# Grouping the value products of an attention stage: one visit of two key blocks instead of two visits of one

**Profiler page.** How to read it: one execution, slowest core, us unless ns; L and a number is a source line. 1 busy time by engine, 2 the same in 40 slices (tenths; PEclk the granted TensorE clock), 3 DMA queues, 4 the chain that set the end, 5 groups by cost and what they waited for, 6 DMA issues and landing times. The chain is left out here.

```text
span 1195.3 us, 28244 instructions
## 1 busy us (share of the span) xinstructions
PE 1111.9 (93%) x8552; PEld 613.9 (51%) x8553; DVE 816.0 (68%) x1418; ACT 698.9 (58%) x1574; POOL 383.1 (32%) x391
## 2 busy tenths in 40 slices
PE   4998898999999999999999999999998789989997
PEld 2664554333343444444443443443343488879996
DVE  4744337777877777887787787787785276666765
ACT  2555452666766766766667667667668434534442
POOL 4644331112422432442442441341443232121111
PEclk9999998899999999999999999999999889999999
DMA  4699973675585595596586586676721665576662
GB/s 145 225 245 327 310 286 155 110 164 116 108 174 121 108 184 116 100 171 141 94 158 134 113 147 120 141 141 112 157 62 49 218 230 187 197 237 238 223 240 93
DMA packets 98408, 197.15 MB, mean 165 GB/s; under 512 B 18397, under 2 KB 59039, under 8 KB 92192
## 3 DMA queue, kind: packets, MB, share of 16 engines
q1 hardware_dynamic: 94928, 187.77, 63.3%
q0 software_dynamic: 3408, 8.46, 2.0%
HBM read 136.71 MB, written 55.13 MB: 160 GB/s over the span
## 5 line engine op out<-in xcount | busy, mean ns | idle before, releaser
L128 DVE TENSOR_REDUCE nm<-psA 128x1 f32<-128x640 f32 x500 | 501.3, 1020 | 150.8 <-PE psA L123 141.8
L1144 ACT ACTIVATE wide<-psS 128x512 f32<-128x512 f32 (+1 forms) x896 | 448.2, 577 | 191.7 <-PE psS L1190 189.7
L1190 PE MATMUL psS<-W 104*128 104x512 bf16 (+3 forms) x1024 | 286.0, 344 | 12.8 <-ACT wide L1144 11.0
L1202 PE MATMUL psO<-wide,W 128*32 128x512 f32 (+3 forms) x2048 | 225.4, 524 | 2.8 <-POOL wide L1021 2.8
L121 PE MATMUL psA<-W 96*128 96x512 bf16 x500 | 193.0, 386 | 7.9 <-DVE nm L128 5.3
L1021 POOL TENSOR_SCALAR_AFFINE_SELECT wide<-wide 128x512 f32<-128x512 f32 x128 | 78.2, 635 | 376.5 <-ACT wide L1144 376.5
L1190 PEld LDWEIGHTS psS<-W 104*128 104x128 bf16 x1024 | 79.1, 97 | 223.0 <-ACT wide L1144 178.9
L1507 ACT ACTIVATE wide<-fH,b1T 128x128 f32<-128x128 f32 x312 | 89.0, 368 | 115.9 <-PE fH L1636 113.5
L122 PE MATMUL psA<-W 96*128 96x128 bf16 x500 | 150.3, 301 | 0.0
L1636 PE MATMUL fH<-hh,W 128*128 128x128 bf16 x1872 | 121.9, 224 | 1.5 <-DVE hh L1549 1.5
L1636 PEld LDWEIGHTS fH<-hh,W 128*128 128x128 bf16 x1872 | 115.2, 100 | 5.1 <-issue 3.1
(11 more groups left out here) (201 smaller groups left out, 1107.4 us busy)
## 6 DMA issues: line engine op xcount, KB each, us to landing
W<-w_split SPq DMA_DIRECT2D x39, 1024.0 KB
W<-qk_parts SPq DMA_DIRECT2D x192, 128.0 KB, 5.2
qk_parts<-part SPq DMA_DIRECT2D x16, 1152.0 KB, 6.0
v_quads<-vs SPq DMA_DIRECT2D x8, 2048.0 KB, 9.6
W<-v_quads SPq DMA_DIRECT2D x32, 512.0 KB, 7.2
stage<-in_L_ffn_w_dram SPq DMA_DIRECT2D x32, 512.0 KB, 4.4
W<-qk_parts SPq DMA_DIRECT2D x192, 64.0 KB, 4.6
w_split<-W SPq DMA_DIRECT2D x16, 512.0 KB, 5.0
```

The lines of the kernel that those rows point to most:

```text
L128: return dve.tensor_reduce(c[f"nm{q % 2}"][:, i, h:h + 1], ps[:, 0:TM + (i + 1) * P], AX.X, ALU.max, negate=True)
L1144: act.activation(pr[g % 2][:, h, 512 * k:512 * k + width(bank)], psS[cols_r.bank(kind, "exp", q, u, k)][:, 0:width(bank)], ACT.Exp).then_i ...
L1190: ins = pe.matmul(ps[:, at:at + nq], ks[q][0:SROWS + MROWS, h, kb * P:(kb + 1) * P], qs[q][0:SROWS + MROWS, h, q0:T], start=True, stop=True)
L1202: ins = pe.matmul(psO[32 * h:32 * h + 32, q0:T], vq[q][:, kb, h, :], pr[g % 2][:, h, at:at + T - q0], start=kb == 0, stop=kb == KB - 1)
```

**Starting point.**

- time, median of 3: 1198.99 us (1198.65 to 1200.03)
- profiled execution: 1197.12 us, span 1195.3 us
- mean granted clock of PE: 0.983 of full speed; 1.00 in the whole attention stage
- attention stage: from about 218 to 940 us of the span
- busy in 580 to 700 us: PE 116.92, DVE 92.76, ACT 81.89, POOL 42.75 us of 120
- PE's largest waits from 220 to 940 us: 11.0 us on ACT's exponential (29 times, longest 0.7), 5.9 on ACT before L700, 3.3 on DVE's row maximum, 2.8 on POOL

**Computes.**

```python
q = layernorm(x) @ Wq                      # 16 heads of 16, 512 queries
kv = concat(mem, layernorm(x)) @ Wkv       # 512 memory keys, then 512 own keys
dots = einsum('bhid,bhjd->bhij', q, k) * scale
dots = where(j > i + 512, -inf, dots)      # memory is seen by all, own keys causally
attn = softmax(dots)
x = x + tanh(g_xattn) * (einsum('bhij,bhjd->bhid', attn, v) @ Wout + bout)
# then: x + tanh(g_ffn) * (the expert of the largest gate, applied to layernorm(x)) * its gate
```

**Modification.** In key groups 1, 2 and 3 of a quad, the two blocks of the group before are done together after step h=2, where they were done one after step h=1 and one after step h=3. The wait on `col_read` (the group's last exponential read) stands in front of the pair; the wait on `cleared` (POOL's causal clearing) is for both blocks at once, and `pv_done`, which frees the `wide` buffer and `psO`, is counted at the end of the pair. The visit after h=1 of group 0 for the group 3 of the quad before stays as it was: it had both blocks already. The instructions and their shapes are the same; only their place in PE's order differs.

```diff
-                def values(n, exped, q, g, parts=(0, 1)):
+                def values(n, exped, q, g):
 
                     pe.wait_ge(col_read, exped)
                     if g >= 2:
-                        pe.wait_ge(cleared, 4 * n + 2 * (g - 2) + parts[-1] + 1)
+                        pe.wait_ge(cleared, 4 * n + 2 * (g - 2) + 2)
                     blocks = [(kb, q0, 512 * k + at) for k, bank in enumerate(banks(g)) for kb, q0, at in bank]
-                    for kb, q0, at in [blocks[part] for part in parts]:
+                    for kb, q0, at in blocks:
                         for h in range(HQ):
                             ins = pe.matmul(psO[32 * h:32 * h + 32, q0:T], vq[q][:, kb, h, :], pr[g % 2][:, h, at:at + T - q0],
                                             start=kb == 0, stop=kb == KB - 1)
-                    if parts[-1] == 1:
-                        ins.then_inc(pv_done, 1)
+                    ins.then_inc(pv_done, 1)
...
-                                if g > 0 and h in (1, 3):
-                                    values(n, cols_r.count(b, kind, "exp", q, 4 * g - 1, 1), q, g - 1, (h // 2,))
+                                if g > 0 and h == 2:
+                                    values(n, cols_r.count(b, kind, "exp", q, 4 * g - 1, 1), q, g - 1)
```

**Predicted.** PE was taken to set the pace in the attention stage, DVE and ACT close behind. Stalls of 1.3 us less 0.66 saved, eased by tail work to +0.4 a quad, add 13 us: 1212 us, range 1195 to 1228.

**After the run.** Run time went up by 4.4%.

The kernel after takes 1251.45 us (median of 4, 1248.1 to 1256.49) against 1198.82 us before (median of 4, the three runs above and one more): a ratio of 1.0445, 95% interval 1.0411 to 1.048. It is 4.5% slower, four times the loss that was forecast. The profiled execution took 1248.1 us, with a span of 1246.4 us. The mean granted clock of PE is again 1.00 over the whole attention stage (218 to 990 us); in that stage it fell to 1.2 GHz twice, at 336 and at 974 us, for some 3 us each, so the clock explains little of the loss.

What follows compares the result with a forecast made beforehand.

Steps and rivals of the forecast that it cites:

- Slower, and in which way: Attention stage: DVE and ACT run dry in the long merged visit, then PE catches up with them; chance of slower 0.75.
- A quad without tail: A bare quad of the attention stage: 1.3 us of new PE stalls less 0.66 us saved, net +0.65 us.
- Tail pieces give PE other work and hide part of it: In most quads, tail work hides part of the stalls: +0.4 us a quad on average, 13 us over 32 quads.
- ACT's term: Steps 2 to 6 of a quad: two more exponentials at 1.15 us against 0.85, 0.3 us of new PE stalls.
- The saving: Three visits fewer in each of 32 quads, about 0.22 us fixed each: 0.66 us a quad, 21 us in all.
- The forecast's other side: If tail work and buffer slack absorb most stalls, the 21 us mostly remain: about 1187 us; chance of faster 0.17.

**Why the prediction was right in its direction and wrong in its size.**

**The main cause.** PE makes the row scores into two PSUM tiles, and DVE takes 1.02 us to read one (a row maximum). A merged visit of values keeps PE away for 1.9 us; DVE empties its two tiles and then idles (1.79 us in the trace, where it idled about 1.0 before). Four steps then follow (three after the quad's last merged visit) in which PE's own work is 0.5 to 0.9 us, faster than DVE's, and after two tiles PE waits. DVE's idle time ahead of its maxima grew by 46 us (148.0 to 193.7), in a kernel that got 53 us slower. What shows it: with the maxima taken over 128 columns only, the merged order took 1186.57 us and the order before 1187.62 us, so the loss of 53 us was gone. With the exponentials a quarter wide and the maxima whole, the merged order still took 1238.68 us.

**Slower, and in which way: right.** The prediction said that DVE and ACT run dry in the long visit and that PE then catches up with them against the small number of PSUM buffers. That is what the trace shows, for DVE.

**A quad without tail: right in kind, too small.** It was put at +0.65 us, 1.3 us of stalls less 0.66 saved. The quads of the first batch went from 21.05 to 21.85 us, but those of the steady batches from 20.77 to 21.91, so +1.1. With the measured saving of 0.5 us the stalls were 1.3 us in the first batch and 1.6 in the steady ones.

**"Tail pieces give PE other work and hide part of it": the step that failed.** The forecast lowered the loss to 0.4 us on average for them, 13 us in all. Measured was 1.6 us on average (53 over 32 quads), and no steady quad with tail lost less than one without: 2.7, 1.7 and 1.1 us against 1.1. The first four pieces of the output projection write into the same two tiles as the row scores, and DVE reads them too and has statistics to make of them. The first three stand in steps 10, 12 and 14. Before the change each of these steps lay between two visits, so DVE had caught up when the piece came; now they lie in or at the end of a run of four steps. PE waited 11.7 us on DVE in front of these pieces, where it had not waited at all. Of the hiding nothing is seen, and leaving out the cast that is told next, two of the three quads with tail lost about 0.6 us more than one without. That this comes from the shared tiles is read from these waits; no run moved the pieces.

**A term that was missing.** In step 8 of one quad a batch DVE's small cast took 1.2 us and not 0.17, because it came to lie inside a GpSimd instruction. With that instruction moved, the merged order took 1243.4 us: 8 of the 53 us.

**The sum of the misses.** A steady batch lost 6.6 us where the forecast had 1.6, four quads at 0.4. Of the 5.0 us between them 2.0 are the quad without tail (1.14 and not 0.65, four times), 1.0 what the tail was to hide, 1.1 what quads with tail lost on top, and 1.0 the cast.

**ACT's term was too large.** Two exponentials were priced at 1.15 us from their mean duration. Back to back, eight took 3.78 us in the merged order's trace, 0.47 each, as neighbours overlap. The stall on ACT in the longest run of steps was 0.36 us before and after; the sum of these waits went from 11.0 to 10.4 us. Cutting ACT's work by half was worth 13 us in the merged order, or some 21 without the falls of PE's granted clock to 1.2 GHz that came with it in five batches.

**The saving was too large, and mostly not collectable.** The fixed part was taken as 0.22 us a visit, 21 us in all, from durations (1.06, 0.85 and 0.86 us) that run to the modelled end of a visit's last matmul. From its start to the start of the next matmul the same visits take 1.00, 0.79 and 0.79 us, which leaves 0.16 us fixed, and 15 us in all. Where neither DVE nor ACT could hold PE up, a quad without tail gained 0.5 us by the merge, 0.17 a visit. But over the whole kernel the two orders with both maxima and exponentials cut short took 1158.63 and 1162.75 us: in one quad a batch both orders wait on the DMA that brings the next quad's shift (8.6 and 8.3 us in all), and the saving ahead of it is lost there. The forecast's other side, 1187 us, supposed that most of this saving could be kept; even with short maxima the merge was worth 1 us.

**What to carry to other kernels.**

Work that one engine does between the pieces it makes for others is also what lets them catch up. Before grouping such work, compare the longest stretch without new pieces, and the pace in the stretch after it, with the buffers between the engines times the consumer's time for one; here 0.17 us saved a visit did not pay for a consumer that idled 1.8 us at a stretch where it had idled 1.0. Extra work that passes through the same buffers should be counted against such a change, not for it. A quick test is to make the consumer's instruction artificially short in both orders: if the difference between the orders goes, it was that consumer.

**What the runs showed of the hardware that had not been expected.**

A cast of 16 values a partition on DVE, 0.17 us by itself, took 1.20 us when it was issued 0.97 us into a GpSimd tensor-tensor of 2.13 us; it ended at 633.05 us and GpSimd's at 633.01. The same happened in 6 of the 7 batches, with 1.18 to 1.46 us; in the seventh the cast met a GpSimd cast, took 0.39 us and ended 0.03 us after it. GpSimd's instruction kept its 2.13 us. With that instruction moved away the cast took 0.17 us. The Trainium skill, "SBUF — State Buffer", section "Who interferes with whom", says that DVE's casts can enter a mode that uses the port pair it shares with GpSimd, and that who issues second is blocked for the whole instruction of the other. This trace agrees in the moment of release: DVE's cast ended 0.04 us after GpSimd's instruction.

The row maxima, which read PSUM, did not suffer. Two of them began at 604.65 us, 0.88 us into another GpSimd tensor-tensor of the same line, which ran to 605.90:

```profile
603.77 2.13 POOL L1031 TENSOR_TENSOR W<-stage,W 128x1024 f32 x1 [0.26 <-POOL W L1028]
```

They took 2.13 us together; two of the same shapes at 626.57 us, issued with GpSimd idle, took 2.12. The same section says that a reduction never contends with GpSimd on this chip; the two numbers agree.

The granted clock of PE, 1.00 in the stage of the kernel before, fell to 0.50 of full speed (1.2 GHz) for some 3 us where PE had just idled long in front of a row score: 1.96 us in the kernel with short exponentials, 1.62 us at 336 us in the merged order. At 634.06 us in the merged order, behind an idle time of 1.35 us, it stayed at 1.00; but so it did behind 2.15 us at 332 us in the kernel with short exponentials, so the idle time alone does not decide it.
